# A two-layer cross-attention and FFN kernel on one core: the order of the first attention's ramp

## The chip, the cores and the metric

One Trainium2 chip, and one of its cores. The core has a matrix engine (PE, TensorE), a vector engine (DVE), a scalar engine (ACT), a general engine (POOL, GpSimd), and SP, which issues DMA transfers here. ACT and POOL issue transfers too, so there are three DMA queues: q1 (SP), q10 (ACT) and q0 (POOL, with its descriptors made by software). The metric is the device time of one execution in microseconds, lower is better.

## The reference

`x` is 4 x 512 x 256, the context 4 x 512 x 256, all in float32. Four blocks are added to `x` in turn: a cross-attention with 16 heads of 16 channels, a mixture of 8 experts (2 per token), a windowed attention with 16 heads of 64, and a quantized gated FFN. The change touches only the first:

```python
x = x + _L0_xattn_ref(_layernorm(x, axis=-1), mask_BxS_ik0, ctx_1024, mask_BxS2_ik1, ...)

def _L0_xattn_ref(x, x_attention_mask, style_tokens, style_attention_mask, ln_w, Wq, Wkv, Wo):
    xq = _layernorm(x, ln_w)                       # dim 256, H = 16 heads, D = 16
    q = (xq @ Wq).reshape(B, S, H, D)
    kv = (style_tokens @ Wkv).reshape(B, -1, 2, H, D)
    k, v = (kv[:, :, 0], kv[:, :, 1])
    scores = jnp.einsum('bshd,blhd->bhsl', q, k) / np.sqrt(D)
    scores = jnp.where(style_attention_mask[:, None, None, :] > 0, scores, NEG)
    attn = jax.nn.softmax(scores, axis=-1)
    out = jnp.einsum('bhsl,blhd->bshd', attn, v)
    out = out * x_attention_mask[:, :, None, None].astype(out.dtype)
    return out.reshape(B, S, dim) @ Wo
```

## The kernel before

Five stages run one after another, each a function: `attention_l0`, `route_l0`, `experts_l0`, `attend_l1`, `ffn_l1`. The engines run programs of their own and meet at semaphores.

In `attention_l0` a batch (512 queries, 512 keys) is worked in four phases, `PHASES = ("k", "v", "h", "q")`, each of two halves: k and v are projections of the context `ctxT[b]`; h turns the normalized tokens `hn` over with `ident`; q projects them. DVE takes each result out of PSUM: `km` (keys times mask), `vaug` (values, in slots whose spare places hold 1.0 from a MEMSET by POOL), `hT` (times `ln_w`), `qm` (scaled). Keys and queries are then split in a high part (ACT, `k_hi`, `q_hi`) and a low part (POOL, L337 and L349), and written to DRAM scratch (`k_scr` by POOL, `q_scr` by SP, L253), with rows of ones and of the mask (POOL, L319, L320, L326). From there SP loads them group by group in another layout: a group is 4 heads of a batch, 16 groups in all (`NGRP0`), each of eight loads into `qs` and `ks` (L282, L283), in four buffers. The first load waits at L278 until all k and q stores of its batch have landed (`k_out`, `q_out`).

Scores are made twice. `fill(i, s)`, s = 0 to 15 (`NFILL`), makes them for group i with L466, and DVE takes the maximum over keys of each with L630. The maxima are split on POOL (`split_max`), turned on DVE (`turn_max`) and pass through DRAM (`put_max` on SP: a store to `max_scr`, L291, a wait, and two loads to `qs`, L294). Then `s2` makes the scores with the maxima subtracted (L477), ACT takes the exponentials (L567), and `pv` multiplies with the values (L486).

The ramp is the code ahead of the loop over the 16 groups. On PE and DVE it is: for b in 0, 1: all four phases of b, then the 16 fills of group b; then the first s2. On DVE there stand also the layernorm of batch 0 ahead of it (`st`, 4 tiles) and that of batches 1 to 3 (`st2`, buffers `ln0b`, 12 tiles) between the phases of batch 0 and its 16 maxima; the mask of batches 1 to 3 is made (L677) after these. In the loop, group i runs its s2 and pv, the fills of group i + 2, and one half of a phase of a later batch (k of batch 2 first); there SP loads group i + 4.

All results of PE that are not L477 or L486 share three banks of PSUM in the order of `item_numbers`: item n waits until item n - 3 has been read. So PE and DVE go through these items in one and the same order.

At the start ACT issues `wk`, `ctxT[0]`, `wv`, and behind `high_q(0)` it issues `ctxT[1]` (L552), the rest of the mask (L553), `wo` (L554) and `ctxT[2]`, `ctxT[3]` (L556).

## Time and profile before

| | |
|---|---|
| median of 3 runs | 1431.24 us (1422.06 to 1432.51) |
| the profiled execution | 1425.73 us |
| its span | 1424.0 us |
| mean granted clock of PE | 0.909 of full |
| busy in the span: PE, DVE, ACT, POOL | 83%, 60%, 41%, 11% |
| DMA moved | 116.45 MB |

Times in the trace count from the start of the span. The profiled execution lies between the lowest run and the median. PE's clock has two levels, 1.2 and 2.4 GHz, shown as 0.5 and 1.0; a figure between them is a mean over a stretch. A timeline row gives start, duration (of all that were merged, if xN), engine, line, operation, out<-in with shapes, count, and in brackets how long the engine had stood idle before, and for whom. SPq, ACTq and POOLq are issues of transfers, whose duration is that of the issue, not of the transfer.

### The profile page before, as it was taken

How to read it: one execution, taken by the hardware profiler on the slowest of the kernel's cores; microseconds unless marked ns; L12 is line 12 of the kernel's file. 1: busy time of each engine (PE TensorE's matmuls, PEld its weight loads, DVE VectorE, ACT ScalarE, POOL GpSimd, SP SyncE). 2: the span in 40 equal slices, each digit the busy share in tenths (PEclk: the TensorE clock that was granted, in tenths of full speed). 3: DMA queues.
4: the chain of work that ended last, by engine and by line, in shares of the span. 5: the costliest groups of instructions: out<-in, count | busy, mean ns of one | idle time of the engine just before them, and what ended most of it. 6: DMA issues, size and time to landing. Idle time of an engine off the chain costs nothing. (4 is left out here: it accounts for less than half of the span.)

```text
span 1424.0 us, 20302 instructions
## 1 busy us (share of the span) xinstructions
PE 1176.7 (83%) x7266; PEld 860.1 (60%) x7266; DVE 848.6 (60%) x1840; ACT 584.8 (41%) x1275; POOL 159.8 (11%) x213
## 2 busy tenths in 40 slices
PE   3398888898729999999967899999998997599239
PEld 2143233344629898999944667776776775477228
DVE  6568776774553331111026877787787688457981
ACT  1034443545103343333324555555455464157560
POOL 4031301000112222222143100000000000000000
PEclk9579999799659999999988999999999999889759
DMA  6442322210575775665322100000000000200001
GB/s 173 159 95 73 107 56 75 59 40 3 187 265 190 253 261 198 208 211 184 119 67 60 31 1 1 16 1 1 1 1 1 1 1 1 109 3 0 1 0 59
DMA packets 55441, 116.45 MB, mean 82 GB/s; under 512 B 9712, under 2 KB 25328, under 8 KB 55216
## 3 DMA queue, kind: packets, MB, share of 16 engines
q1 hardware_dynamic: 44528, 89.72, 19.1%
q0 software_dynamic: 8896, 21.52, 5.4%
q10 hardware_dynamic: 1920, 3.93, 0.8%
q8 instruction: 60, 0.98, 0.3%
q14 instruction: 37, 0.30, 0.1%
HBM read 92.46 MB, written 22.68 MB: 81 GB/s over the span
## 5 line engine op out<-in xcount | busy, mean ns | idle before, releaser
L630 DVE TENSOR_REDUCE nmax<-psum 128x1 f32<-128x512 f32 x256 | 160.0, 680 | 37.5 <-PE psum L466 37.4
L567 ACT ACTIVATE probs<-psum 128x1024 f32<-128x1024 f32 x128 | 124.3, 1022 | 140.5 <-PE psum L477 140.5
L1101 ACT ACTIVATE hidT<-psum,b1T 128x128 f32<-128x128 f32 x312 | 88.8, 368 | 153.9 <-PE psum L1063 153.9
L1132 DVE TENSOR_TENSOR y<-psum,b 128x256 f32<-128x256 f32 x39 | 16.6, 425 | 220.9 <-PE psum L1074 220.9
L1063 PE MATMUL psum<-xT,w 128*128 128x128 f32 x1248 | 146.9, 277 | 0.0
L1063 PEld LDWEIGHTS psum<-xT,w 128*128 128x128 f32 x1248 | 143.8, 194 | 0.1
L1074 PE MATMUL psum<-w_all,hidT 128*128 x624 | 141.0, 379 | 0.0
L466 PE MATMUL psum<-ks,qs 50*128 50x512 f32 x256 | 105.6, 539 | 38.3 <-DMA ks<-k_scr 28.4
L1486 ACT ACTIVATE pr<-psum,nmax 128x256 f32<-128x256 f32 (+1 forms) x256 | 132.4, 530 | 7.0 <-DVE nmax L1595 4.2
L1074 PEld LDWEIGHTS psum<-w_all,hidT 128*128 128x128 f32 x624 | 115.8, 190 | 14.0
L466 PEld LDWEIGHTS psum<-ks,qs 50*128 50x128 f32 x256 | 43.4, 207 | 123.7 <-DVE nmax L630 68.9
L1408 PE MATMUL psum<-ident,pr 128*128 128x128 f32 x640 | 96.3, 282 | 24.0 <-DVE pr L1609 13.7
L1493 ACT ACTIVATE prT<-psum 128x768 f32<-128x768 f32 x64 | 45.1, 704 | 169.7 <-PE psum L1408 169.7
L1408 PEld LDWEIGHTS psum<-ident,pr 128*128 128x128 f32 x640 | 72.9, 142 | 62.0 <-DVE pr L1609 28.4
L1595 DVE TENSOR_REDUCE nmax<-psum 128x2 f32<-128x512 f32 (+1 forms) x128 | 99.0, 815 | 0.0
L1422 PE MATMUL psum<-prT,v 128*64 128x128 f32 x1280 | 87.7, 281 | 3.1 <-ACT prT L1493 3.1
L1609 DVE TENSOR_SCALAR pr<-pr,inv 128x256 f32<-128x256 f32 (+1 forms) x256 | 87.5, 384 | 4.5
L1396 PE MATMUL psum<-kT,qT 64*128 64x384 f32 (+1 forms) x512 | 89.0, 467 | 0.7 <-ACT qT L1468 0.7
L1781 PE MATMUL psum<-wdT,gate 128*128 128x256 f32 x192 | 44.7, 398 | 49.7 <-ACT gate L1838 49.7
L1422 PEld LDWEIGHTS psum<-prT,v 128*64 128x64 f32 x1280 | 69.2, 138 | 26.2 <-issue 20.3
L486 PE MATMUL psum<-probs,vaug 128*32 128x512 f32 x512 | 76.0, 669 | 10.7 <-DVE turned L643 9.8
L477 PE MATMUL psum<-qs,ks 52*128 52x512 f32 x256 | 69.5, 455 | 13.1 <-DMA qs<-max_scr 11.3
(312 smaller groups left out, 1950.2 us busy)
## 6 DMA issues: line engine op xcount, KB each, us to landing
w<-in_w SPq DMA_DIRECT2D x39, 1024.0 KB, 5.3
w_all<-in_w SPq DMA_DIRECT2D x8, 1024.0 KB, 12.4
ys_scr<-y POOLq DMA_DIRECT2D x39, 128.0 KB, 2.0
ks<-k_scr SPq DMA_DIRECT2D x32, 144.0 KB
qs<-q_scr SPq DMA_DIRECT2D x32, 136.0 KB
x_tok<-in_x SPq DMA_DIRECT2D x4, 512.0 KB, 8.7
ctxT<-in_ctxT ACTq DMA_DIRECT2D x4, 512.0 KB, 9.0
k_scr<-k_hi POOLq DMA_DIRECT2D x8, 256.0 KB, 4.3
```

Source lines behind the costliest of these rows:

```text
L466: nc.tensor.matmul(ps, rows(qs[n], h, 0, R_MAX)[:, p, t * P:(t + 1) * P], rows(ks[n], h, 0, R_MAX)[:, p, :], start=True, stop=True).then_i ...
L567: nc.scalar.activation(probs[:, c % 2, 2 * p:2 * p + 2], psum[:, S2_FIRST + 2 * p:S2_FIRST + 2 * p + 2], ACT.Exp).then_inc(probs_ready, 1)
L630: v.tensor_reduce(nmax[:, i % NBUF, at:at + 1], got("max", i, s), AX.X, ALU.max, negate=True).then_inc(item_read, 1)
L1063: last = nc.tensor.matmul(ps_h[j % 2][:, m], w1_bufs[j % NB][:, k, m * P:(m + 1) * P], xT[:, j % 2, k], start=k == 0, stop=k == KC - 1)
L1074: last = nc.tensor.matmul(ps_y[j % 2], hidT[:, j % 2, m], w, start=m == 0, stop=m == MH - 1)
L1101: nc.scalar.activation(hidT[:, j % 2, m], ps_h[j % 2][:, m], ACT.Gelu_apprx_tanh, bias=bias).then_inc(T_ready, 1)
L1396: last = mm(psum[:, 2 * (u % 2) + a, 0:w], qT[half, g % 2, qt * P:(qt + 1) * P], kT[half, g % 2, k0 * P:k0 * P + w], start=True, stop=True)
L1408: last = nc.tensor.transpose(psum[:, T_BANK + a, c * P:(c + 1) * P], pr[:, u % NPR, a, c * P:(c + 1) * P], ident[:])
L1422: last = mm(psum[DH1 * a:DH1 * (a + 1), OUT_BANK, qt * P:(qt + 1) * P], vv[:, k0 + c, p * P + a * DH1:p * P + (a + 1) * DH1], prT[:, u % 2 ...
L1486: last = nc.scalar.activation(pr[:, u % NPR, a, 0:w], psum[:, 2 * (u % 2) + a, 0:w], ACT.Exp, bias=nmax[:, u % NPR, a:a + 1], accum_out=su ...
L1595: v.tensor_reduce(nmax[:, u % NPR], psum[:, 2 * (u % 2):2 * (u % 2) + 2, 0:w], AX.X, ALU.max, negate=True).then_inc(max_ready, 1)
L1609: last = v.tensor_scalar(pr[:, u % NPR, a, 0:w], pr[:, u % NPR, a, 0:w], inv[:, u % NPR, a:a + 1], None, ALU.mult)
```

## The change

- A table `RAMP0` sets the ramp's order: k, h, q, v of batch 0; k, v of batch 1, then the fills of group 0; h, q of batch 1, then the fills of group 1. PE, DVE and `item_numbers` follow it.
- PE no longer waits for `ident` and `wv` ahead of its first matmul, but ahead of h and of v (a semaphore of its own, `wv_in`); the wait for `wo` moves into `output`.
- ACT issues `ctxT[1]` and the rest of the mask at the start, and `wo`, `ctxT[2]`, `ctxT[3]` behind `high_q(1)`.
- The low part of batch 0's queries is made on DVE (`low_q`) and not on POOL. That of batch 1 stays on POOL.
- POOL sets one of the three `vaug` ahead of batch 0's keys, and the other two behind the stores of these keys; `split_max(0)` moves behind the k stores of batch 1.
- DVE starts the layernorm of batches 1 to 3 behind k and v of batch 1, and makes the mask of batches 1 to 3 ahead of k of batch 1.

```diff
 PHASES = ("k", "v", "h", "q")
+RAMP0 = ((0, ("k", "h", "q", "v"), None), (1, ("k", "v"), 0), (1, ("h", "q"), 1))
...
-            for n in range(NV):
-                pool.memset(vaug[n][:], 1.0).then_inc(set_ready, 1)
+            pool.memset(vaug[0][:], 1.0).then_inc(set_ready, 1)
...
             mask_rows(0)
             projections(0, "k")
-            projections(0, "q")
-            split_max(0)
+            for n in range(1, NV):
+                pool.memset(vaug[n][:], 1.0).then_inc(set_ready, 1)
             for b in range(1, B):
                 mask_rows(b)
             projections(1, "k")
+            split_max(0)
             projections(1, "q")
...
-            pe.wait_ge(built, 2)
-            pe.wait_ge(w_in, 32)
-            for b in range(2):
-                for phase in PHASES:
-                    if phase == "q" and b == 0:
+            pe.wait_ge(w_in, 16)
+            for b, phases, group in RAMP0:
+                for phase in phases:
+                    if b == 0 and phase == "h":
+                        pe.wait_ge(built, 2)
+                    if b == 0 and phase == "q":
                         pe.wait_ge(q_in, 32)
+                    if b == 0 and phase == "v":
+                        pe.wait_ge(wv_in, 16)
                     for k in range(KC):
                         project(b, phase, k)
-                for s in range(NFILL):
-                    fill(b, s)
+                for s in range(NFILL if group is not None else 0):
+                    fill(group, s)
...
-            act.dma_start(wv[:], wv_dram.rearrange("(k p) n -> p k n", p=P)).then_inc(w_in, 16)
+            act.dma_start(wv[:], wv_dram.rearrange("(k p) n -> p k n", p=P)).then_inc(wv_in, 16)
+            act.dma_start(ctxT[:, 1], ctxT_dram[1].rearrange("(k p) n -> p k n", p=P)).then_inc(ctx_in[1], 16)
+            act.dma_start(kv_i[:, S:], kvmask_dram[S:].partition_broadcast(P)).then_inc(kv_rest, 16)
...
-            act.dma_start(ctxT[:, 1], ctxT_dram[1].rearrange("(k p) n -> p k n", p=P)).then_inc(ctx_in[1], 16)
-            act.dma_start(kv_i[:, S:], kvmask_dram[S:].partition_broadcast(P)).then_inc(kv_rest, 16)
-            act.dma_start(wo[:], wo_dram).then_inc(wo_in, 16)
-            for b in range(2, B):
-                act.dma_start(ctxT[:, b], ctxT_dram[b].rearrange("(k p) n -> p k n", p=P)).then_inc(ctx_in[b], 16)
             act.wait_ge(mask_ready, 2)
             mask_value(S, T)
             high_k(1)
             high_q(1)
+            act.dma_start(wo[:], wo_dram).then_inc(wo_in, 16)
+            for b in range(2, B):
+                act.dma_start(ctxT[:, b], ctxT_dram[b].rearrange("(k p) n -> p k n", p=P)).then_inc(ctx_in[b], 16)
...
-            for b in range(2):
-                for phase in PHASES:
+            def low_q(b, m):
+                dve.wait_ge(q_hi_ready, b * KC + m + 1)
+                v.tensor_tensor(parts["q_lo"][:, m], qm[:, m], parts["q_hi"][:, m].bitcast(F32), ALU.subtract).then_inc(q_lo_ready, 1)
+
+            for b, phases, group in RAMP0:
+                for phase in phases:
+                    if b == 1 and phase == "k":
+                        dve.wait_ge(kv_rest, 16)
+                        v.tensor_scalar(kv[:, S:], kv_i[:, S:], 0.0, None, ALU.is_gt).then_inc(mask_ready, 1)
+                        dve.wait_ge(mask_ready, 2)
                     for k in range(KC):
                         keep(b, phase, k)
-                if b == 0:
+                    if b == 0 and phase == "q":
+                        for m in range(KC):
+                            low_q(0, m)
+                if group == 0:
                     dve.wait_ge(x_in, 16 * B)
                     layernorm_steps(nc, chain, x_tok, TPB, hn[:, TPB:], st2, True, hn_ready, NT - TPB)
-                for s in range(NFILL):
-                    maximum(b, s)
-                    if b and s == 2:
+                for s in range(NFILL if group is not None else 0):
+                    maximum(group, s)
+                    if group == 1 and s == 2:
                         turn_max(0)
```

PE's order at its start, before the change (k projections into which `wk` goes, v with `wv`, h with `ident`, q with `wq`, fills with `ks,qs`, s2 with `qs,ks`; xN is N in a row):

```order
L395 MATMUL psum<-ctxT,wk 128x512 x4
L403 MATMUL psum<-wv,ctxT 128x256 x8
L410 MATMUL psum<-ident,hn 128x128 x8
L417 MATMUL psum<-hT,wq 128x512 x4
L466 MATMUL psum<-ks,qs 128x512 x16
L395 MATMUL psum<-ctxT,wk 128x512 x4
L403 MATMUL psum<-wv,ctxT 128x256 x8
L410 MATMUL psum<-ident,hn 128x128 x8
L417 MATMUL psum<-hT,wq 128x512 x4
L466 MATMUL psum<-ks,qs 128x512 x16
L477 MATMUL psum<-qs,ks 128x512 x4
```

And after it, the same stretch:

```order
L394 MATMUL psum<-ctxT,wk 128x512 x4
L409 MATMUL psum<-ident,hn 128x128 x8
L416 MATMUL psum<-hT,wq 128x512 x4
L402 MATMUL psum<-wv,ctxT 128x256 x8
L394 MATMUL psum<-ctxT,wk 128x512 x4
L402 MATMUL psum<-wv,ctxT 128x256 x8
L466 MATMUL psum<-ks,qs 128x512 x16
L409 MATMUL psum<-ident,hn 128x128 x8
L416 MATMUL psum<-hT,wq 128x512 x4
L466 MATMUL psum<-ks,qs 128x512 x16
L477 MATMUL psum<-qs,ks 128x512 x4
```

The v projections of batch 0 (first `wv` row) stand behind q, and k and v of batch 1 ahead of the first 16 fills; h and q of batch 1 alone are left between the two runs of fills.

DVE's order behind the layernorm of batch 0, before (`ln0b_stats` opens the layernorm of batches 1 to 3, whose end the 16 maxima of group 0 follow directly):

```order
L587 TENSOR_TENSOR km<-psum,kv_i 128x512 x2
L595 COPY vaug<-psum 128x32x16 x2
L600 TENSOR_SCALAR hT<-psum,lnw 128x512 x2
L605 TENSOR_SCALAR qm<-psum 128x512 x2
L100 BN_STATS ln0b_stats<-x_tok 128x6 x12
```

And after:

```order
L589 TENSOR_TENSOR km<-psum,kv_i 128x512 x2
L602 TENSOR_SCALAR hT<-psum,lnw 128x512 x2
L607 TENSOR_SCALAR qm<-psum 128x512 x2
L668 TENSOR_TENSOR q_lo<-qm,q_hi 128x512 x2
L597 COPY vaug<-psum 128x32x16 x2
L674 TENSOR_SCALAR kv_i<-kv_i 128x1536
L589 TENSOR_TENSOR km<-psum,kv_i 128x512 x2
L597 COPY vaug<-psum 128x32x16 x2
L101 BN_STATS ln0b_stats<-x_tok 128x6 x12
```

The two `q_lo` are new on DVE. The layernorm of batches 1 to 3 has moved behind the mask, k and v of batch 1, and stands directly ahead of the 16 maxima as before.

## Rows read from the trace of the kernel before

**Rows 1.** The page's slices of the span (40 of 35.6 us), PE's busy tenths

```profile
PE   3398888898729999999967899999998997599239
```

**Rows 2.** Tile hn, first 50 us: count, duration ns min/median/max, first and last start

```profile
L118 DVE TENSOR_SCALAR hn<-x_tok,ln_r,ln_nm x4: 394/401/4473, 16.4 to 21.5; 128x256 f32<-128x256 f32 x4
```

**Rows 3.** Timeline, 15 to 34 us: start, duration, engine, line, operation, idle before it

```profile
15.45 5.31 POOL L322 MEMSET vaug<- 128x2048 f32 x3
...
16.23 0.16 DVE L116 SCALAR_TENSOR_TENSOR ln_nm<-ln_mv,ln_r 128x4 f32<-128x4 f32 x1
...
16.43 5.43 DVE L118 TENSOR_SCALAR hn<-x_tok,ln_r,ln_nm 128x256 f32<-128x256 f32 x4
...
21.79 1.28 DVE L587 TENSOR_TENSOR km<-psum,kv_i 128x512 f32<-128x512 f32 x2
...
25.16 1.40 DVE L600 TENSOR_SCALAR hT<-psum,lnw 128x512 f32<-128x512 f32 x2
...
26.71 3.67 PE L417 MATMUL psum<-hT,wq 128*128 128x512 f32 x8 [1.32 <-DVE hT L600]
...
30.14 1.26 POOL L349 TENSOR_TENSOR q_lo<-qm,q_hi 128x512 fp32r<-128x512 f32 x1 [1.34 <-ACT q_hi L546]
...
30.42 0.69 DVE L605 TENSOR_SCALAR qm<-psum 128x512 f32<-128x512 f32 x1 [1.02 <-PE psum L417]
...
31.02 4.00 DVE L100 BATCH_NORM_STATS2 ln0b_stats<-x_tok 128x6 f32<-128x256 f32 x12
...
31.42 0.75 SPq L253 DMA_DIRECT2D q_scr<-q_lo  x1
...
33.80 0.76 SPq L253 DMA_DIRECT2D q_scr<-q_hi  x1
```

**Rows 4.** Waits of SP's DMA queue, 0 to 170 us: total, times, longest

```profile
SPq L278 <- DMA q_scr<-q_hi: 12.5, 1, 12.5
```

**Rows 5.** Timeline, 47 to 60 us, the first load and the first scores

```profile
47.13 0.35 SPq L282 DMA_DIRECT2D qs<-q_scr  x1
...
58.74 1.22 PE L466 MATMUL psum<-ks,qs 50*128 50x512 f32 x3 [28.36 <-DMA ks<-k_scr]
...
59.57 9.66 DVE L630 TENSOR_REDUCE nmax<-psum 128x1 f32<-128x512 f32 x16 [14.25 <-PE psum L466]
```

**Rows 6.** DMA traffic, 31 to 48 us: total, and ACT's queue (share of 16 engines)

```profile
DMA packets 1830, 4.25 MB, mean 250 GB/s; under 512 B 217, under 2 KB 217, under 8 KB 1830
...
q10 hardware_dynamic: 1104, 2.88, 50.6%
```

**Rows 7.** Timeline, 68 to 98 us, batch 1's phases up to the loop

```profile
68.21 5.57 PE L395 MATMUL psum<-ctxT,wk 128*128 128x512 f32 x8
...
73.61 3.62 PE L403 MATMUL psum<-wv,ctxT 128*128 128x256 f32 x16
...
77.07 1.04 PE L410 MATMUL psum<-ident,hn 128*128 128x128 f32 x8
...
83.20 0.69 DVE L605 TENSOR_SCALAR qm<-psum 128x512 f32<-128x512 f32 x1 [1.02 <-PE psum L417]
...
85.83 0.54 SPq L291 DMA_DIRECT2D max_scr<-mpartsT  x1
...
91.82 1.64 PE L477 MATMUL psum<-qs,ks 52*128 52x512 f32 x4
...
98.07 2.58 PE L395 MATMUL psum<-ctxT,wk 128*128 128x512 f32 x4
```

**Rows 8.** DMA issues, 12 to 31 us: count, KB each, median us to landing

```profile
k_scr<-k_lo POOLq DMA_DIRECT2D x2, 256.0 KB, 5.4
```

**Rows 9.** Windows: length, busy us of PE, PEld, DVE, ACT, POOL, PEclk, DMA share, GB/s

```profile
65.00:70.00 5.00, 5.00 (x8) 2.26 (x8) 5.00 (x9) 0.00 (x0) 0.71 (x1) 0.50 0.38 120
...
75.00:80.00 5.00, 3.68 (x21) 2.93 (x20) 2.70 (x4) 0.24 (x1) 3.89 (x6) 1.00 0.87 126
```

**Rows 10.** DMA traffic, 47 to 60 us, the loads alone

```profile
DMA packets 895, 1.46 MB, mean 112 GB/s; under 512 B 184, under 2 KB 184, under 8 KB 895
```

More of the change, by code:

```diff
@@ L150, in put @@
         number[name] = len(number)
-    def projections(b):
-        for phase in PHASES:
+    for b, phases, group in RAMP0:
+        for phase in phases:
             for k in range(KC):
                 put(phase, b, k)
-    for b in range(2):
-        projections(b)
-        for s in range(NFILL):
-            put("max", b, s)
+        for s in range(NFILL if group is not None else 0):
+            put("max", group, s)
     for i in range(NGRP0):
@@ L226, in attention_l0 @@
         x_in, kv_in, kv_rest, w_in, wo_in, built = own("x_in"), own("kv_in"), own("kv_rest"), own("w_in"), own("wo_in"), own("ident_built")
-        q_in, ctx_in = own("wq_in"), [own(f"ctx_in{b}") for b in range(B)]
+        wv_in, q_in, ctx_in = own("wv_in"), own("wq_in"), [own(f"ctx_in{b}") for b in range(B)]
         link, hn_ready, mask_ready, kneg_ready, set_ready = own("dve_link"), own("hn_ready"), own("mask_ready"), own("kneg_ready"), own("ones_set")
@@ L431, in output @@
                 ps = take(number["y", b, half])
+                pe.wait_ge(wo_in, 16)
                 pe.wait_ge(normalised, (b + 1) * NG0)
@@ L589, in keep_v @@
             def keep_v(b, half):
-                if b == 0 and half == 0:
-                    dve.wait_ge(set_ready, NV + 1)
+                if b < 2 and half == 0:
+                    dve.wait_ge(set_ready, NV + 1 if b else 2)
                 if b >= NV:
@@ L663, in _ @@
             dve.wait_ge(q_in, 32)
-            for b in range(2):
-                for phase in PHASES:
+            def low_q(b, m):
+                dve.wait_ge(q_hi_ready, b * KC + m + 1)
+                v.tensor_tensor(parts["q_lo"][:, m], qm[:, m], parts["q_hi"][:, m].bitcast(F32), ALU.subtract).then_inc(q_lo_ready, 1)
+            for b, phases, group in RAMP0:
+                for phase in phases:
+                    if b == 1 and phase == "k":
+                        dve.wait_ge(kv_rest, 16)
+                        v.tensor_scalar(kv[:, S:], kv_i[:, S:], 0.0, None, ALU.is_gt).then_inc(mask_ready, 1)
+                        dve.wait_ge(mask_ready, 2)
                     for k in range(KC):
                         keep(b, phase, k)
-                if b == 0:
+                    if b == 0 and phase == "q":
+                        for m in range(KC):
+                            low_q(0, m)
+                if group == 0:
                     dve.wait_ge(x_in, 16 * B)
                     layernorm_steps(nc, chain, x_tok, TPB, hn[:, TPB:], st2, True, hn_ready, NT - TPB)
-                for s in range(NFILL):
-                    maximum(b, s)
-                    if b and s == 2:
+                for s in range(NFILL if group is not None else 0):
+                    maximum(group, s)
+                    if group == 1 and s == 2:
                         turn_max(0)
-                if b == 0:
-                    dve.wait_ge(kv_rest, 16)
-                    v.tensor_scalar(kv[:, S:], kv_i[:, S:], 0.0, None, ALU.is_gt).then_inc(mask_ready, 1)
-                    dve.wait_ge(mask_ready, 2)
             for i in range(NGRP0):
```

1 line of the change is left out of this document (removed).

## Prediction

> **What bounds the kernel now.** I read the page first: PE is busy eight or nine tenths of most slices, but three tenths of the first two (35.6 us each) [rows 1], so the ramp of the first attention is a stretch of its own with its own limits. I then followed the timeline of the first 100 us, engine by engine, and the waits of the DMA queue. The reader is to see a chain of four links that run one after another, until the main loop's first score matmul (L477) starts.
>
> First link: queries of batch 0. `hn` is complete at 21.86 because the first of its four TENSOR_SCALARs took 4473 ns where the median is 401 [rows 2]. It ended when POOL's three MEMSETs of `vaug` did (15.45 + 5.31 = 20.76) [rows 3]. Then come km, the v copies, hT at 25.16, and qm, which ends at 30.42 + 0.69 = 31.11 [rows 3]. Second link: SP issues the four stores of q from 31.42 to 34.56 [rows 3], then waits 12.5 us for them (L278) [rows 4] and can issue the first load only at 47.13 [rows 5]. Meanwhile ACT's queue (q10) alone takes 50.6% of the DMA engines with 2.88 MB of later contexts, mask and `wo` [rows 6]. Third: group 0's loads are issued from 47.13 on and land for the first L466 matmul at 58.74, for which PE had stood 28.36 us; DVE, through with the second layernorm at 59.57 - 14.25 = 45.32, had stood 14.25 us [rows 5]. Its 16 maxima end at 59.57 + 9.66 = 69.23. Fourth: PE then computes k, v, h and q of batch 1 in one row from 68.21, with DVE mostly waiting; its last qm ends at 83.20 + 0.69 = 83.89, fill(1) follows, and at 91.82 the main loop's first L477 [rows 7].
>
> **The change, part by part.** *Memsets.* One MEMSET of 5.31 / 3 = 1.77 stays before `hn`, so POOL is done at 17.2. Of the 4.47 us the first `hn` loses 3.5 to 3.6 and `hn` is complete at 18.3. The other two (3.5 us) move behind batch 0's k stores, that is to about 25.5 to 29 on POOL (its k chain follows km, which moves ahead by as much). There they lie beside the two new DVE subtractions of `low_q`. The trace shows two cases beside a MEMSET: the TENSOR_SCALAR was held for the whole of it, but a SCALAR_TENSOR_TENSOR that reads two SBUF tiles ran in its usual 0.16 us at 16.23 with the MEMSET under way [rows 2, 3]. `low_q` is of the second kind, so I take 0; were it held like the first, the sum below would be 3.5 us smaller, and that stays as the other bound. The Trainium skill (SBUF — State Buffer, Who interferes with whom) has a DVE instruction with two SBUF inputs held only by a GpSimd instruction that reads SBUF, which a MEMSET does not; by that rule the 3.5 us do not come.
>
> *Queries ahead of values.* After 18.3 the two km take 1.28 [rows 3] and hT can start at 19.6 instead of 25.16: 5.6 earlier, of which 3.6 is the memset's and 2.0 the values' that stood in between. With the spacing of before, qm ends at 31.11 - 5.6 = 25.5, and q's matmuls end at 26.71 + 3.67 - 5.6 = 24.8 [rows 3]. The subtraction goes from POOL to DVE, which takes it up behind the second qm; no row shows it, and I bound it by km's 0.64 (half of 1.28; same 512 columns, two inputs) from below and by POOL's 1.26 for the same operation from above [rows 3], and take 0.7, nearer the row of its own engine. So SP stores from 26.2; four stores at the pace of before (3.1 us) end at 29.3 instead of 34.56.
>
> *Later contexts.* `ctxT[1]` and the rest of the mask go to ACT's queue at the start (behind wk, ctxT[0], wv, so what batch 0 needs is not behind them), `wo` and ctxT[2], [3] go behind batch 1's q_hi. Nothing then runs beside the q stores. A store of that size with free engines landed in 5.4 us (k_lo) [rows 8], against 12.5 after the last issue of q in the crowd [rows 4]. So q is out at 29.3 + 5.4 = 34.7 and SP loads 12.4 us earlier than at 47.13. Group 0 took 58.74 - 47.13 = 11.6 us [rows 5], which puts it at 46.3.
>
> *Batch 1's k and v first.* On PE behind q: v of batch 0 (3.62 [rows 7]), k of batch 1 (3.67 at the full clock, the price of the q matmuls of the same shape), v of batch 1 (3.62), from 24.8 to 35.7; the last copy ends at 36.4. DVE's own work meanwhile (1.4 for low_q, four v copies and two km at 0.7, a compare for the mask) is some 6.6 us in 11 and hides under PE. Only then does DVE start the second layernorm, 31.02 to 45.32 before, 14.3 us [rows 3, 5]: it ends at 50.7. So the cover turns round: the load (46.3) is no longer what the maxima wait for, DVE is. They start at 50.7 instead of 59.57, a gain of 8.9. The load has 4.4 us of slack; in it run, as they did not before, batch 1's k stores (four of 256 KB) and three mask row stores (64 KB each) on POOL's queue. I take 0.8 off for what they may delay: **8.1**.
>
> *The fourth link.* Before, 14.66 us lay between the last maximum (69.23) and the end of the last qm (83.89) [rows 5, 7]. Now only h and q of batch 1 are there. In the warm state of before, from the first transpose at 77.07 to 83.89 is 6.8 us [rows 7], and PE starts about 1 us before the last maximum, so 5.8. But PE comes out of a rest at half clock (granted 0.50 at 65 to 70, 1.00 only at 75 to 80) [rows 9], and before it was k of batch 1 that paid for it: 5.57 against 3.67 for q at the full clock, the same eight matmuls [rows 3, 7]. Now h and q pay. All cold would be 1.04 + 3.67 = 4.7 more, 10.5. k's excess was 1.9, h adds a little and leaves a pause in the middle: I take 8.1, near the warm end. The gain is **6.5** (bounds 4.2 and 8.9).
>
> *The late loads' new place.* `wo`, ctxT[2] and ctxT[3] (1.5 MB) are issued 0.7 us after the last qm; put_max(0), two small transfers in a row (issued at 85.83, used at 91.82) [rows 7], starts about a microsecond later and shares the engines. Before nothing large ran beside it. It is needed right at the end of fill(1). Bounds 0 and 4 (two transfers, each 2 us longer); I take **1.0** off. ctxT[2] itself is wanted by the matmul at 98.07, 14.2 us after the last qm [rows 7]; with 1 MB ahead of and in it, at the 0.17 MB per us of q10 in [rows 6] (2.88 / 17), it takes 6 us plus some 2 to arrive: hidden, with some 5 us to spare. What waits behind it on PE, if it is late, is the whole main loop. That `wo` is waited for later (output, not before the loop) costs nothing, it lands ahead of ctxT[2].
>
> Sum: 8.1 + 6.5 - 1.0 = 13.6 us. The main loop and all behind it only start earlier: nothing after the ramp is loaded or prefetched while it runs, so nothing there can swallow the gain. From the profiled execution's own 1425.73 that gives 1412.1; the runs shown have a median of 1431.24 (1422.06 to 1432.51), which would give 1417.6. The profiled one lies between the lowest and the median, so I say 1415.
>
> **Rivals.** *A, the load becomes the wait again.* Against the 4.4 us of slack stand 1.05 MB of k stores and 0.19 MB of mask rows. Group 0's loads moved at only some 0.11 MB/us alone [rows 10]; if the POOL queue's bytes were served in turn with them at that pace, 1.24 MB is 11 us more, and group 0 lands at 57.6: gain of the third link 1.1 instead of 8.1, sum 6.6, some 1422. It decides from 4.4 us of delay on. For it: the loads took 11.6 us with nothing beside them, so they are limited by something narrower than the total. Against: in the crowd the engines moved 250 GB/s together [rows 6], twice as much, so there is room. Of up to 11 us of delay the first 4.4 are free, so it takes much of the worst case to be felt: I give A 0.2. The Trainium skill (DMA: Bandwidth & Descriptors, Why a DMA increments its semaphore by 16 and not by 1) has a transfer spread over as many of 16 engines as divides its outer dimensions: then the 34 rows of a query load lie on two engines and a mask row store on two, which speaks for A; no row here shows the engines one by one.
>
> *B, all bounds on the good side.* Warm clock for h and q, no collision: 8.9 + 8.9 = 17.8, some 1411. 0.17: k of batch 1, starting cold, lost only 1.9 us to the clock.
>
> *C, slower: the late contexts.* If ctxT[2] is not there when PE comes to k of batch 2, PE stands with scores and values queued behind it. It costs nothing up to 14.2 us after the last qm, and makes the kernel slower only if it lands 13.6 us after that, 28 us after issue. Even the crowded q stores were there 12.5 us after their issue [rows 4]. 0.03.
>
> *D, `low_q` is held by the memsets* or the q stores land like in the crowd: DVE and its layernorm go 3.5 later: gain 10, some 1418. 0.1. It would still be within 1% of before.
>
> **How the numbers follow.** The forecast (gain 10 to 16) has 0.5, A 0.2, B 0.17, D 0.1, C 0.03. A gain of 1%, about what can be told from no change here, is 14.3 us and lies just above the forecast: of the forecast's 0.5 some 0.2 falls above it, with most of B, and a little of the scatter of the runs (10 us between them) on either side: faster 0.42, same 0.54, slower 0.04. The range reaches from B with a quick run, 1404, to A with a slow one, 1427.
>
> **What would show it.** Right: `hn` without an instance over 1 us; q stores from about 26; SP's first load near 35; the first maximum near 51 with DVE busy up to it (its idle before it under 1 us, PE's long wait now put down to DVE's layernorm or a load landed before); L477 near 78. Wrong: the first maximum with several us of idle for L466 (A); q_lo far over 0.7 us or held (D); PE idle ahead of the matmul of k, batch 2 (C); `max_scr` to first L477 more than 6 us apart (the last term).

## The result and the profile after

Over 20 runs each, the changed kernel takes 1421.77 us (1418.61 to 1434.68) and the kernel before 1430.24 us (1422.06 to 1441.2): a ratio of 0.995 with the 95% interval 0.9929 to 0.9972. That is some 7 us (4 to 10) where 13.6 were forecast. The two profiled executions are alike as a whole (spans 1424.1 and 1424.0), so the ramp has to be read by its own landmarks.

| us from the start of the span | before | forecast | after |
|---|---|---|---|
| first `hn` complete | 21.86 | 18.3 | 18.34 |
| last qm of batch 0 ends | 31.11 | 25.5 | 28.78 |
| first load issued | 47.13 | 34.7 | 38.40 |
| second layernorm ends | 45.32 | 50.7 | 53.33 |
| group 0's first matmul | 58.74 | (46.3) | 58.83 |
| first maximum | 59.57 | 51.5 | 59.66 |
| last qm of batch 1 ends | 83.89 | 69.3 | 77.71 |
| first L477 | 91.82 | 78.2 | 87.25 |

First the timeline of the changed kernel up to the loads, the rows that answer to [rows 3]; the columns are the same.

```profile
9.05 6.03 PE L394 MATMUL psum<-ctxT,wk 128*128 128x512 f32 x8 [9.05 <-DMA ctxT<-in_ctxT]
...
15.40 1.82 POOL L320 MEMSET vaug<- 128x2048 f32 x1
...
16.38 1.96 DVE L119 TENSOR_SCALAR hn<-x_tok,ln_r,ln_nm 128x256 f32<-128x256 f32 x4
...
18.49 1.94 PE L409 MATMUL psum<-ident,hn 128*128 128x128 f32 x8 [3.41 <-DVE hn L119]
...
21.36 6.69 PE L416 MATMUL psum<-hT,wq 128*128 128x512 f32 x8 [0.94 <-DVE hT L602]
...
28.09 0.69 DVE L607 TENSOR_SCALAR qm<-psum 128x512 f32<-128x512 f32 x1 [2.25 <-PE psum L416]
...
28.70 1.47 DVE L668 TENSOR_TENSOR q_lo<-qm,q_hi 128x512 fp32r<-128x512 f32 x2
```

`hn` is held no longer: the four take 1.96 us, as the single MEMSET ends at 17.22. But PE had worked on k from 9.05 and then stood 3.41 us for `hn`, and now q takes 6.69 us where [rows 3] has 3.67 for the same eight matmuls, and the transposes 1.94 for 1.04. From 18.5 on, behind its pause, PE is granted half, where the kernel before is granted 1.00 throughout from 18.5 to 28. The row gives the stretch, its length, busy us of PE, PEld, DVE, ACT, POOL, PEclk, DMA share, GB/s:

```profile
18.50:28.00 9.50, 8.56 (x17) 4.34 (x18) 3.23 (x5) 1.86 (x3) 7.69 (x8) 0.53 0.41 96
```

The clock fell exactly ahead of the part that is in a hurry. The new `low_q` costs 0.74 each.

Then the loads and the maxima, answering to [rows 5]:

```profile
38.40 0.35 SPq L281 DMA_DIRECT2D qs<-q_scr  x1
...
38.49 0.62 POOL L252 DMA_DIRECT2D k_scr<-k_hi  x1 [0.30 <-POOL k_lo L335]
...
39.12 9.36 SPq L281 DMA_DIRECT2D qs<-q_scr  x1
...
58.83 1.22 PE L466 MATMUL psum<-ks,qs 50*128 50x512 f32 x3 [20.43 <-DMA ks<-k_scr]
...
59.66 9.66 DVE L632 TENSOR_REDUCE nmax<-psum 128x1 f32<-128x512 f32 x16 [6.33 <-PE psum L466]
```

SP's third issue takes 9.36 us, from 39.12 to 48.48. Before the change none of group 0's eight issues took over 0.4. POOL issues the three mask rows from 35.10 to 36.89 and the first two of the four stores of batch 1's keys at 38.49 and 39.09, right at its beginning. The group arrives 20.43 us after the first issue, not 11.6. DVE stands 6.33 us although its layernorm now ends 8 us later than before.

What the queues moved in the 8 us from 40 to 48 (packets, MB, share of the 16 engines' time), and SP's wait for q, answering to [rows 4]:

```profile
q0 software_dynamic: 413, 0.72, 62.6%
q1 hardware_dynamic: 69, 0.14, 5.7%
```

```profile
SPq L277 <- DMA q_scr<-q_hi: 5.6, 1, 5.6
```

The wait for the q stores is 5.6 us (12.5 before): that part did what it should. But POOL's queue has 62.6% of the engines' time, and SP's, which is wanted, gets 0.14 MB through. That is not only slow traffic: as long as the third issue stands, no further load is given to the queue, and from 46 to 48 SP's queue moves nothing at all, while POOL's has 55% of the engines' time.

The rest of the ramp, answering to [rows 7]:

```profile
71.27 5.64 PE L416 MATMUL psum<-hT,wq 128*128 128x512 f32 x8 [1.01 <-DVE hT L602]
...
79.65 0.54 SPq L290 DMA_DIRECT2D max_scr<-mpartsT  x1
...
85.42 0.53 SPq L293 DMA_DIRECT2D qs<-max_scr  x2
...
87.25 1.22 PE L477 MATMUL psum<-qs,ks 52*128 52x512 f32 x4 [0.83 <-DMA qs<-max_scr]
```

The last qm ends at 77.71. From the last maximum (69.32) to there are 8.39 us, 6.27 less than before. From there to L477 it is 9.54 instead of 7.93, and the two steps of put_max are 5.8 us apart (2.8 before). So the ramp's gain at L477 is -0.09 (loads) + 6.27 - 1.61 = 4.57 us.

What the loop makes of it varies. In this pair 4.3 us of gain are still there at 113.57, and at 320 to 330 PE is granted 0.50 in the after and 0.83 in the before, and the gain is gone:

Before:

```profile
320.00:330.00 10.00, 9.26 (x48) 3.30 (x47) 8.44 (x16) 5.71 (x6) 0.00 (x0) 0.83 0.02 4
```

After:

```profile
320.00:330.00 10.00, 10.00 (x42) 3.46 (x36) 5.62 (x10) 4.71 (x5) 0.00 (x0) 0.50 0.01 2
```

Such stretches come in every kernel below at other places. In the profiled execution of the first experiment below, PE is granted 0.60 from 300 to 340 where the kernel before has 0.96. Such a stretch can move an end by several us either way, which is why each experiment is read at the ramp's landmarks, and only the longer series of runs by their ratio.

### The profile page after: what moved, and what is told of

Read it like the earlier page. It is cut to its first block and busy times, and to the rows that moved or that the text cites. A ratio compares the mean times of both kernels' runs of the same rounds, so it can differ in the third digit from the quotient of the medians.

```text
span 1424.1 us, 20304 instructions
## 1 busy us (share of the span) xinstructions
PE 1188.6 (83%) x7266; PEld 865.7 (61%) x7266; DVE 846.8 (59%) x1842; ACT 585.0 (41%) x1275; POOL 155.9 (11%) x211
## 5 line engine op out<-in xcount | busy, mean ns | idle before, releaser
L466 PE MATMUL psum<-ks,qs 50*128 50x512 f32 x256 | 109.1, 555 | 30.7 <-DMA ks<-k_scr 20.4
L477 PE MATMUL psum<-qs,ks 52*128 52x512 f32 x256 | 72.4, 475 | 12.6 <-DMA qs<-max_scr 11.1
## 6 DMA issues: line engine op xcount, KB each, us to landing
w_all<-in_w SPq DMA_DIRECT2D x8, 1024.0 KB, 12.3
```

What stands on the lines that cost most here:

```text
L466: nc.tensor.matmul(ps, rows(qs[n], h, 0, R_MAX)[:, p, t * P:(t + 1) * P], rows(ks[n], h, 0, R_MAX)[:, p, :], start=True, stop=True).then_i ...
```

## The experiments

All are against the changed kernel unless they say otherwise. The text calls them e1 to e13, by the beginning of their labels, and calls the first s2 matmul L477 also where added lines give it another number (L478, L485). A ratio is the time over that of the kernel before; e2, e3, e5 and e11 were run once each, so they have none and are read at the ramp alone. `loaded[0]` reaches `LOADS` when group 0 is loaded, so a wait on it holds an engine until then.

**Do POOL's transfers hold up the loads?** Three kernels. In the first all of them wait:

```diff
+            pool.wait_ge(loaded[0], LOADS)
             for b in range(1, B):
                 mask_rows(b)
             projections(1, "k")
```

> The changed kernel, but POOL issues the mask rows and the k stores of batch 1 only when group 0 is loaded. Theory (POOL's transfers slow group 0's loads): the first load is issued at about 38.4 as in the changed kernel, but the loads take about 11.6 us as before the change and not 20.4, so group 0 is there near 50; the maxima then wait for DVE's second layernorm and start near 53.4 instead of 59.66, L477 near 81 instead of 87.25, and no issue on SP takes 9 us. Rival 1 (loads are slow because they follow directly on the stores of the same scratch, or because of SP's own queue): still about 20 us and a first maximum at 59 to 60. Rival 2 (only the clock matters): the same, no change.

The layernorm's last part, its first fill and a subtraction of POOL (the first load is issued at 38.86):

```profile
49.86 5.50 DVE L119 TENSOR_SCALAR hn<-x_tok,ln0b_r,ln0b_nm 128x256 f32<-128x256 f32 x12
...
51.17 1.22 PE L467 MATMUL psum<-ks,qs 50*128 50x512 f32 x3 [12.27 <-DMA ks<-k_scr]
...
53.28 1.27 POOL L335 TENSOR_TENSOR k_lo<-km,k_hi 128x512 fp32r<-128x512 f32 x1
```

From the first issue to the first matmul 12.3 us, as the theory has it, and in the window from 40 to 48 SP's queue moves 0.91 MB where it moved 0.14:

```profile
q1 hardware_dynamic: 566, 0.91, 40.6%
```

No issue on SP takes over 2.03 us until 49; the longest of the ramp is 6.72, at 58.72, when POOL's stores have been let go. The maxima start at 55.29, not at 53.4: the 12 `hn` take 5.50 us instead of 3.97, with POOL's subtraction (53.28 to 54.55) now beside them. L477 comes at 84.96 and not at 81, with put_max 7.0 us long. Ratio to before 0.9942 (0.9914 to 0.997).

The second kernel lets only batch 1's k wait (its subtractions and stores):

```diff
             for b in range(1, B):
                 mask_rows(b)
+            pool.wait_ge(loaded[0], LOADS)
             projections(1, "k")
```

> Only the four k stores of batch 1 wait for group 0; the three mask row stores stay where the changed kernel has them. If the k stores do the slowing: loads take about 12 us, first maximum near 53.4. If it is the mask rows (64 KB each, few partitions): loads stay near 20 us and the first maximum near 59.7. If both share it: in between, 14 to 17 us.

The third lets only the mask rows wait:

```diff
+            projections(1, "k")
+            pool.wait_ge(loaded[0], LOADS)
             for b in range(1, B):
                 mask_rows(b)
-            projections(1, "k")
```

> Only the three mask row stores of batches 1 to 3 wait (behind the k stores of batch 1 and for group 0). If the k stores do the slowing: loads near 20 us as in the changed kernel. If the mask rows do it: near 12 us and a first maximum near 53.4.

The first load is issued at 37.46 and 38.09 in these two. SP's longest issue for group 0 and the one behind it, and the first fill:

With the k stores late:

```profile
38.18 4.50 SPq L281 DMA_DIRECT2D qs<-q_scr  x1
...
51.08 1.22 PE L467 MATMUL psum<-ks,qs 50*128 50x512 f32 x3 [13.56 <-DMA ks<-k_scr]
```

With the mask rows late:

```profile
43.98 2.67 SPq L281 DMA_DIRECT2D qs<-q_scr  x1
...
53.05 1.22 PE L467 MATMUL psum<-ks,qs 50*128 50x512 f32 x3 [15.10 <-DMA ks<-k_scr]
```

That is 13.6 us with the mask rows alone beside the loads and 15.0 with the k stores alone, where neither gives 12.3. With both it is 20.4 in the changed kernel, and 17.5, 18.9 and 18.9 in the three kernels below that leave POOL's order as it is (e5, e4, e11). So each costs little by itself, 1.3 and 2.7 us, and the two together 5 to 8. That is not quite any of the cases that were expected: neither kind does the slowing alone, and their shares do not add up to the whole. One reserve: in e3 the k stores start 1.5 us ahead of the first load (36.60), in the changed kernel 0.1 behind it (in e4 and e5 0.4 and 0.1 ahead). What the queues moved in e3 from 40 to 48:

```profile
q0 software_dynamic: 430, 0.77, 39.9%
q1 hardware_dynamic: 507, 0.81, 29.1%
```

POOL's queue moved as much as in the changed kernel (0.77 MB for 0.72), and SP's 0.81 beside it instead of 0.14. So the bytes of the k stores by themselves do not take the loads' place. Single times of 1419.71 and 1421.29 us.

**Is it the early start of PE that costs it the clock?**

```diff
+            pe.wait_ge(built, 2)
             pe.wait_ge(w_in, 16)
             for b, phases, group in RAMP0:
```

> The changed kernel, but PE waits for the identity ahead of its first matmul, as before the change (start near 12.9 instead of 9.05). Theory (the early start lets PE rest for 3.4 us ahead of h, and the clock falls just there): h takes about 1.04 instead of 1.94 and q 3.67 instead of 6.69, the last qm of batch 0 ends near 25.5 instead of 28.78, SP's first load comes near 35.2 instead of 38.40. What follows of it depends on the collision of the loads: the first maximum 0 to 3.2 us earlier. Rival (the clock falls whatever stands ahead of h, since k of batch 0 is a small burst in any case): q stays near 6.7 and the first load near 38.4.

Its first matmuls:

```profile
13.76 6.72 PE L394 MATMUL psum<-ctxT,wk 128*128 128x512 f32 x8 [13.76 <-POOL ident L314]
...
20.32 1.04 PE L409 MATMUL psum<-ident,hn 128*128 128x128 f32 x8
...
22.67 3.67 PE L416 MATMUL psum<-hT,wq 128*128 128x512 f32 x8 [1.32 <-DVE hT L603]
```

h takes 1.04 and q 3.67 again, with a granted clock of 1.00 from 18.5 to 28 (0.53 in the changed kernel). That holds for all: in the five kernels whose PE waits for the identity and that have the changed order, q takes 3.67, and in the six whose PE starts early 5.20 to 6.72. The last qm ends at 27.07 rather than near 25.5, since PE now comes to h only when k is done, and k started late here (13.76, with the identity) and took 6.72; in e7 below, with 13.24 and 6.08, it ends at 25.92, and in e13, with 12.83 and 5.56, at 25.40, the forecast's time. So the first load comes at 37.14 and not at 35.2, and the loads still take 18.9 us. L477 at 84.84. Ratio 0.9931 (0.9908 to 0.9954).

**What lengthens put_max?** First the late loads are issued sooner, beside groups 1 to 3:

```diff
             high_k(1)
+            act.wait_ge(loaded[0], LOADS)
+            act.dma_start(wo[:], wo_dram).then_inc(wo_in, 16)
+            for b in range(2, B):
+                act.dma_start(ctxT[:, b], ...).then_inc(ctx_in[b], 16)
             high_q(1)
-            act.dma_start(wo[:], wo_dram).then_inc(wo_in, 16)
-            ...
```

> The changed kernel, but ACT issues wo, ctxT[2] and ctxT[3] when group 0 is loaded (near 59), ahead of its last two q_hi, and not beside put_max(0). Theory (these 1.5 MB lengthen put_max): from the issue of the max_scr store to that of the two loads of qs 2.8 us as before the change and not 5.8, and from the end of the last qm (77.7) to L477 about 7.9 us instead of 9.5, L477 near 85.7. The price may be that groups 1 to 3 load later, which has slack. Rival (put_max is slow since SP's own queue still holds loads): unchanged 5.8 and 9.5.

The two steps of put_max:

```profile
77.22 0.54 SPq L290 DMA_DIRECT2D max_scr<-mpartsT  x1
...
85.88 0.53 SPq L293 DMA_DIRECT2D qs<-max_scr  x2
```

The theory's 2.8 us did not come, it is 8.7: SP's last load was issued at 75.91 here (71.33 in the changed kernel), and put_max stands behind it in the same queue. L477 comes at 87.80. So this run speaks for the rival, or for both. The next one puts them where SP has no loads left, behind put_max:

```diff
             high_q(1)
-            act.dma_start(wo[:], wo_dram).then_inc(wo_in, 16)
+            act.wait_ge(max_in[0], MAX_IN)
             for b in range(2, B):
                 act.dma_start(ctxT[:, b], ...).then_inc(ctx_in[b], 16)
+            act.dma_start(wo[:], wo_dram).then_inc(wo_in, 16)
```

> The changed kernel with one edit: ctxT[2], ctxT[3] and wo (in this order) are issued when put_max(0) has landed. Theory (they were what lengthened put_max): 2 to 3 us from the max_scr store to the loads of qs, not 5.8; last qm to L477 about 7.9 us and not 9.5. Rival (it was the tail of SP's own loads, delayed by POOL's transfers): still near 5.8.

The two steps of put_max, and L477:

```profile
78.42 0.54 SPq L290 DMA_DIRECT2D max_scr<-mpartsT  x1
...
80.45 0.54 SPq L293 DMA_DIRECT2D qs<-max_scr  x2
...
84.40 1.64 PE L477 MATMUL psum<-qs,ks 52*128 52x512 f32 x4
```

2.0 us, and 7.92 from the end of the last qm (76.48) to L477, though the group loads took 18.9 us here too. So in the changed kernel it was the late loads that lengthened it. Both effects hold over all kernels here: with the late loads beside it put_max takes 5.2 to 8.0 us (changed, e1 to e4, e9), behind it 2.0 to 3.4 (e8, e11, e12, e13); and where its store is issued less than 3 us behind SP's last load it takes 7.2 to 8.7 with none of them beside it (e5, e7, e10).

**How much is the reordering worth at all?** The kernel before, with ACT's transfers alone moved:

```diff
             act.dma_start(wv[:], ...).then_inc(w_in, 16)
+            act.dma_start(ctxT[:, 1], ...).then_inc(ctx_in[1], 16)
+            act.dma_start(kv_i[:, S:], ...).then_inc(kv_rest, 16)
...
             high_q(0)
-            act.dma_start(ctxT[:, 1], ...).then_inc(ctx_in[1], 16)
-            act.dma_start(kv_i[:, S:], ...).then_inc(kv_rest, 16)
-            act.dma_start(wo[:], wo_dram).then_inc(wo_in, 16)
-            for b in range(2, B):
-                act.dma_start(ctxT[:, b], ...).then_inc(ctx_in[b], 16)
...
             high_q(1)
+            act.dma_start(wo[:], wo_dram).then_inc(wo_in, 16)
+            for b in range(2, B):
+                act.dma_start(ctxT[:, b], ...).then_inc(ctx_in[b], 16)
```

PE's wait for `wo_in` goes from the ramp into `output`.

> The kernel before with the new places of ACT's transfers alone (ctxT[1] and the rest of the mask at the start; wo, ctxT[2], ctxT[3] behind q_hi of batch 1; PE's wait for wo at the output). Order of phases, memsets and low parts as before. Theory: q stores issued from 31.4 to 34.6 land in 5.6 us and not 12.5, first load near 40.3 instead of 47.1; nothing of POOL beside the loads, so 11.6 us, group 0 near 52, first maximum near 52.8 (layernorm done at 45.3): 6.8 us earlier than before. The last qm 14.7 after the maxima as before, put_max longer by 1.5 to 3: L477 near 87, about as early as in the changed kernel, whose reordering then brings nothing by itself. Rival (the loads are slow right behind the stores in any case): group 0 near 58, L477 near 93.

The second differs from it in the last lines:

```diff
             high_q(1)
-            act.dma_start(wo[:], wo_dram).then_inc(wo_in, 16)
+            act.wait_ge(max_in[0], MAX_IN)
             for b in range(2, B):
                 act.dma_start(ctxT[:, b], ...).then_inc(ctx_in[b], 16)
+            act.dma_start(wo[:], wo_dram).then_inc(wo_in, 16)
```

> The kernel before with ACT's transfers alone moved, as in e9_loads_alone, but wo and the late contexts behind put_max(0). Order of phases, memsets, low parts as before. Theory: first maximum near 52.9 as there; put_max 2 to 3 us and not 7.0, so L477 near 85 and not 88.0: earlier than the changed kernel (87.25) with none of its reordering. Rival (put_max is as slow as with the loads beside it): 88.

In the first, and in the second:

```profile
52.09 1.22 PE L467 MATMUL psum<-ks,qs 50*128 50x512 f32 x3 [21.77 <-DMA ks<-k_scr]
...
79.06 0.54 SPq L291 DMA_DIRECT2D max_scr<-mpartsT  x1
...
86.09 0.53 SPq L294 DMA_DIRECT2D qs<-max_scr  x2
```

```profile
79.08 0.54 SPq L291 DMA_DIRECT2D max_scr<-mpartsT  x1
...
82.47 0.54 SPq L294 DMA_DIRECT2D qs<-max_scr  x2
```

The loads start at 39.97 and 39.60, take 12.1 us, and the first maximum is at 52.92 and 52.51, about 7 us earlier than in the changed kernel. With the late loads beside put_max 7.0 us go there, behind it 3.4. L477 at 88.03 and 85.06: the second beats the changed kernel's 87.25 without any of its reordering, though by the ratios it can't be told apart from it. Ratios 0.9963 (0.9935 to 0.9991) and 0.9944 (0.9915 to 0.9974).

**The repairs together.** The first kernel has the diffs of e1, e4 and e5 in one:

```diff
+            pool.wait_ge(loaded[0], LOADS)
             for b in range(1, B):
                 mask_rows(b)
...
+            pe.wait_ge(built, 2)
             pe.wait_ge(w_in, 16)
...
             high_k(1)
-            high_q(1)
+            act.wait_ge(loaded[0], LOADS)
             act.dma_start(wo[:], wo_dram).then_inc(wo_in, 16)
             for b in range(2, B):
                 act.dma_start(ctxT[:, b], ...).then_inc(ctx_in[b], 16)
+            high_q(1)
```

> The changed kernel with three repairs: POOL's mask rows and k stores of batch 1 wait for group 0, PE waits for the identity ahead of its first matmul (clock kept up through q), and ACT issues wo and the late contexts when group 0 is loaded. Theory: first load near 37.1 (as measured with PE's wait alone), group 0 there near 49.3, the second layernorm ends near 51.7 plus 1.5 for POOL's subtractions beside it (as measured with the waits alone), first maximum near 53, last qm near 71, L477 near 79: 12 to 13 us earlier than before the change (91.82), 8 earlier than the changed kernel. Time against before 0.988 to 0.992 if the loop passes it on. Rival (k stores, mask rows and 1.5 MB of late loads all at once behind group 0 hold up groups 1 to 3 or k_lo): L477 at 83 or later.

The second has those of e1, e4 and e11, so that its late loads stand behind `act.wait_ge(max_in[0], MAX_IN)`.

> As the kernel with all three repairs, but ctxT[2], ctxT[3] and wo are issued only when put_max(0) has landed. Theory: put_max free of them, L477 near 79; ctxT[2] is then issued at L477's start and takes about 6 us for the projection of k, batch 2, that PE reaches 6 us later: a wait of 0 to 3 us there. So equal to the sooner issue at L477 and 0 to 3 us later at the 256th step. Rival C of the prediction (late contexts hold the loop) would show as a wait above 3 us at that matmul.

The second, from the layernorm on:

```profile
46.64 7.04 DVE L119 TENSOR_SCALAR hn<-x_tok,ln0b_r,ln0b_nm 128x256 f32<-128x256 f32 x12
...
74.02 0.54 SPq L290 DMA_DIRECT2D max_scr<-mpartsT  x1
...
75.98 0.53 SPq L293 DMA_DIRECT2D qs<-max_scr  x2
...
80.01 1.64 PE L478 MATMUL psum<-qs,ks 52*128 52x512 f32 x4
```

L477 at 82.00 in the first (79 expected; put_max takes 7.2 us there), 80.01 in the second, and no wait for ctxT at the projection behind it. Both have a ratio of 0.990 (0.9877 to 0.993, 0.9873 to 0.9936), half of a per cent below the changed kernel's, though the intervals overlap at their ends. In the second `hn` takes 7.04 us. If that is POOL's subtraction beside it, it can go ahead of the wait:

```diff
+            for m in range(KC):
+                pool.wait_ge(k_hi_ready, KC + m + 1)
...
+                nc.gpsimd.tensor_tensor(parts["k_lo"][:, m], km[:, m], ...).then_inc(k_lo_ready, 1)
             pool.wait_ge(loaded[0], LOADS)
             for b in range(1, B):
                 mask_rows(b)
-            projections(1, "k")
+            for m in range(KC):
+                pool.wait_ge(k_lo_ready, KC + m + 1)
+                store(pool, k_scr, K_ROWS, 1, m, k_out)
```

> As the kernel with the loads behind put_max, but POOL makes the two k_lo of batch 1 at once, and only the mask rows and stores wait for group 0. Theory (the layernorm's 12 hn, which took 7.04 us there against 3.97 before the change, were held by POOL's subtractions beside them): hn back at 4.0, first maximum near 50.5 instead of 53.6, L477 near 77 instead of 80.0, 14 to 15 us earlier than before the change. Rival (hn is held by the descriptor work of POOL's transfers, or the last waits move to the load): hn stays near 7, L477 at 80. Time against before about 0.989.

Layernorm, the long issue, and put_max:

```profile
46.61 4.01 DVE L119 TENSOR_SCALAR hn<-x_tok,ln0b_r,ln0b_nm 128x256 f32<-128x256 f32 x12
...
51.55 8.38 SPq L281 DMA_DIRECT2D ks<-k_scr  x1
...
70.60 0.54 SPq L290 DMA_DIRECT2D max_scr<-mpartsT  x1
...
78.38 0.53 SPq L293 DMA_DIRECT2D qs<-max_scr  x2
```

`hn` is back at 4.01 and the first maximum at 50.55: as the theory has it. But L477 stays at 80.22, as put_max now takes 7.8 us with no late loads beside it: it comes earlier and meets the tail of the loads of groups 1 to 3, which POOL's stores have held up (an issue on SP of 8.38 us at 51.55; the last load is issued at 67.95, in e8 at 65.66). Ratio 0.9892 (0.9856 to 0.9927), the lowest, and its interval lies just below that of the changed kernel (from 0.9929); 0.989 was expected, but a ratio that is known to 0.4% says nothing of the 3 us by which L477 missed. The last kernel therefore lets POOL's stores wait for all four groups, behind `split_max(0)`:

```diff
-            pool.wait_ge(loaded[0], LOADS)
+            split_max(0)
+            pool.wait_ge(loaded[3], LOADS)
             for b in range(1, B):
                 mask_rows(b)
             for m in range(KC):
                 pool.wait_ge(k_lo_ready, KC + m + 1)
                 store(pool, k_scr, K_ROWS, 1, m, k_out)
-            split_max(0)
```

> As e10_low_early_store_late, but POOL's mask rows and k stores of batch 1 wait for the loads of all four groups (and stand behind split_max(0)). Theory (in e10 the stores, let go behind group 0, slowed the loads of groups 1 to 3, and put_max(0) stood behind these in SP's queue, 7.8 us): first maximum near 50.5 as there, put_max 2 to 4 us instead of 7.8, L477 near 77, 15 us earlier than before the change (91.82). Rival (SP's loads alone last that long, as the span from first to last issue was 26 us before the change, so put_max stands behind their tail however POOL behaves): put_max 6 us or more, L477 near 79. Time against before 0.985 to 0.99.

L477, the late loads on ACT, and PE's wait for the exponentials:

```profile
75.31 1.64 PE L485 MATMUL psum<-qs,ks 52*128 52x512 f32 x4
...
74.02 10.82 ACTq L571 DMA_DIRECT2D ctxT<-in_ctxT  x2
...
87.28 0.79 PE L485 MATMUL psum<-qs,ks 52*128 52x512 f32 x2 [10.32 <-ACT probs L579]
```

And on SP in the same stretch:

```profile
78.24 7.86 SPq L252 DMA_DIRECT2D q_scr<-q_hi  x1
```

L477 at 75.31, 16.5 us ahead of before, more than was expected. And then the loop stands: POOL's stores now run beside ACT's late loads, whose issue takes 10.82 us; ACT issues them ahead of its first exponentials, so these come at 86.20 and PE waits 10.32 us for them. Put_max takes 2.8 us, so in e10 it was the stores of POOL that held it up. Ratio 0.997 (0.9948 to 0.9992). That is near rival C's place, but not its mechanism: PE waits for ACT, which stands at an issue, and not for `ctxT[2]`. Some 5 more of the 16.5 us are gone at the last group; PE is granted 0.70 from 220 to 300 where the kernel before has 0.87.

| kernel | group 0's loads | first maximum | put_max | first L477 | gain there | gain at the last group | ratio |
|---|---|---|---|---|---|---|---|
| before | 11.6 | 59.57 | 2.8 | 91.82 | | | 1 |
| changed | 20.4 | 59.66 | 5.8 | 87.25 | 4.6 | 0.0 | 0.995 |
| e1 | 12.3 | 55.29 | 7.0 | 84.96 | 6.9 | -5.2 | 0.9942 |
| e2 | 13.6 | 53.56 | 8.0 | 83.62 | 8.2 | 7.8 | one run |
| e3 | 15.0 | 53.87 | 8.0 | 84.31 | 7.5 | 4.8 | one run |
| e4 | 18.9 | 56.85 | 5.2 | 84.84 | 7.0 | 6.2 | 0.9931 |
| e5 | 17.5 | 56.23 | 8.7 | 87.80 | 4.0 | 5.8 | one run |
| e11 | 18.9 | 57.63 | 2.0 | 84.40 | 7.4 | 4.2 | one run |
| e9 | 12.1 | 52.92 | 7.0 | 88.03 | 3.8 | 0.2 | 0.9963 |
| e12 | 12.1 | 52.51 | 3.4 | 85.06 | 6.8 | 7.8 | 0.9944 |
| e7 | 11.6 | 51.92 | 7.2 | 82.00 | 9.8 | 9.4 | 0.9903 |
| e8 | 11.6 | 53.60 | 2.0 | 80.01 | 11.8 | 12.1 | 0.9904 |
| e10 | 12.1 | 50.55 | 7.8 | 80.22 | 11.6 | 9.3 | 0.9892 |
| e13 | 12.0 | 49.86 | 2.8 | 75.31 | 16.5 | 1.0 | 0.997 |

All times in us of the one profiled execution, except the ratios. Put_max is from the issue of its store to that of its loads; the last group is that whose output is normalised at 363.51 before the change.

Put_max runs beside the fills of group 1, and only its excess is felt. From the last qm to L477 it is 7.92 or 7.93 us in each of the five kernels in which put_max takes at most 3.4 us, and in the nine others it is longer by what put_max takes over some 4.1 (9.54 with 5.77 in the changed kernel, 10.91 with 7.01 in e1, 12.52 with 8.66 in e5).

## Why the prediction was wrong

The forecast was 13.6 us of gain and 1415 us, the likeliest class within 1% of before. The result lies in the range and in that class, but the gain is half the forecast, and two of its steps failed. In the profiled pair the ramp's gain is 4.57, 9.0 less than the sum. Of these 9.0 us, 5.6 are the wait for group 0's loads, 2.6 the layernorm that ends late because of q, 0.6 the late loads and 0.2 the fourth link.

- **Memsets: right.** `hn` complete at 18.34 (18.3). `low_q` 0.74 (0.7), and not held: in the kernel e7 both ran from 25.84 beside MEMSETs from 25.67 to 29.23, at 681 and 692 ns. Rival D did not happen. What was held, on DVE, was `hn`, beside a MEMSET in [rows 2] and beside a subtraction of POOL in e1 and e8 (5.50 and 7.04 us; 4.01 with the subtraction moved, e10). By the Trainium skill (SBUF — State Buffer, Who interferes with whom) a TENSOR_SCALAR on DVE can take the port pair that it shares with GpSimd, and whichever of the two comes second is then held, while a TENSOR_TENSOR with two inputs in SBUF is held only by a GpSimd instruction that reads SBUF; the trace agrees with both halves.
- **Queries ahead of values: the step "With the spacing of before, qm ends at 31.11 - 5.6 = 25.5" failed.** It carried over 3.67 us for q from [rows 3] without asking what PE does ahead of it. PE, let go at 9.05, had finished k when `hn` came, stood 3.4 us, and was at half clock for h and q: qm ends 3.3 us late, at 28.78. The prediction did not price PE's earlier start at all; e4, e7 and e13 show that with it undone the last qm ends at 27.07, 25.92 and 25.40.
- **Later contexts: right.** The q stores land in 5.6 us (5.4 forecast).
- **The load, "I take 0.8 off for what they may delay": the step that decided.** The term was mis-sized: POOL's transfers cost the loads 8.8 us (20.4 against 11.6). The first error had moved the layernorm's end by 2.6 (53.3) and the first load by 3.7 (38.4), which left 3.3 us of slack and not 4.4, so the group came 5.5 us behind the layernorm. The outcome is that of rival A (0.2), with 8.8 us out of the 11 that it allowed; e1, e2 and e3 show that POOL's transfers do it.
- **Rival A's mechanism is not what the runs show.** It had POOL's bytes served in turn with the loads at 0.11 MB/us, which by its own pace makes 9.5 us of the 1.05 MB of k stores and 1.7 of the 0.19 MB of mask rows. Alone they cost 2.7 (e3) and 1.3 (e2), and in e3 the two queues moved 1.59 MB in 8 us, 0.2 MB/us. So the argument against A, that the engines had room, holds for the k stores alone. What the prediction has nowhere is that with both kinds in flight an issue on SP stands for 9.36 us, in which SP hands over no further load. Why it stands is open.
- **The fourth link: right.** 6.27 for 6.5; q again at half clock for most of its length (5.64). In the other kernels with this order the same stretch takes 7.9 to 9.4 us (8.39 here, 8.1 forecast), so the close hit is partly luck.
- **The late loads: 1.61 for 1.0**, and shown by e11. Where put_max comes sooner behind the group loads it is 3 to 4 us, the bound of the prediction (e1 to e3). The prediction did not see that put_max shares SP's queue with that tail, which decides it in e5, e7 and e10.
- **"nothing there can swallow the gain"** does not hold for one execution. The clock's falls in the loop go with ends that move by several us in either direction: e1 gains 6.9 at L477 and has lost 5.2 at the last group (granted 0.87 from 92 to 363, before 0.92), e12 has 6.8 there and 7.8 at the last group (0.93). That the clock alone does it is not shown. Over 20 runs the 0.5% is compatible with the 4.6 us of the ramp (its interval reaches from 4.0 to 10.2).

## What to carry to other kernels

When a wait is taken away and another engine's transfers move into the gap, their price is not the sum of their bytes: here 1.2 MB from POOL's queue cost a load stage 9 us, while its two parts alone cost 1.3 and 2.7. So keep the range wide there, and try the wait that holds the other traffic back: it brought the first maximum 4.4 us forward (e1). Try the plainest part of a change alone, too: moving only ACT's loads, with no reordering, brought the first maximum 7 us forward (e12), where the whole change brought nothing. An early start of PE is no gift if a pause follows just ahead of the urgent matmuls. And whoever hides a transfer behind one wait should look who issues it: e13 won 16 us in the ramp and lost 10 of them to an issue that stood in front of the exponentials.

## What the hardware showed that was not expected

An issue on SP or ACT takes mostly 0.3 to 0.8 us, and up to 3.6 behind other loads before the change. It takes 5 to 11 us when POOL's mask rows and k stores go one after the other while loads are issued: 9.36 at 39.12 (changed), 6.72 at 58.72 (e1), 9.37 at 49.70 (e8), 8.38 at 51.55 (e10), 7.02 at 66.34 (e12), 7.86 on SP and 10.82 on ACT (e13). With one kind alone it does not come to that: at most 3.3 beside the k stores (e3 from 36.6, e2 from 52.8), 4.50 and 3.61 beside the mask rows (e2, e3). A single issue of 7.11 us, at 54.32 in e5, has none of POOL's issues near it, but the 1.5 MB of late loads, issued from 55.38.

In e13 the queues moved this from 80 to 84 us:

```profile
q0 software_dynamic: 158, 0.25, 48.0%
q1 hardware_dynamic: 18, 0.03, 2.2%
```

SP's queue has 2.2% of the engines' time and ACT's nothing, while POOL's own 0.25 MB in 4 us is slow too: q0 holds the engines half of the time. What in the two kinds of stores together makes the issue stand was not tried.

The tail of the group loads runs at 0.10 MB in 2 us with 12.8% of 16 engines, which is the share of two of them (2/16 = 12.5%).

The row is of the kernel before, from 78 to 80 us, 5 us and more after the last load was issued:

```profile
q1 hardware_dynamic: 48, 0.10, 12.8%
```

The rule of the Trainium skill (DMA: Bandwidth & Descriptors, Why a DMA increments its semaphore by 16 and not by 1) spreads a transfer over the largest number of engines up to 16 that divides the outer dimensions of both its sides, which for a load of 34 rows of queries is two. This row agrees. It had been quoted for rival A.

Two kinds of transfers that cost the loads 1.3 and 2.7 us alone cost them 5 to 8 together (e1 to e5, e11). Why they do not simply add was not tried.
